# Rotary embedding from two half-sized component units instead of a product and its partner product

## The diff under test

The rows of a unit are chosen anew. A unit holds only first components (of two groups of heads in the second layer; of all keys and all queries in the first layer), and the next unit holds the second components. The partner products are gone. VectorE treats two units together: six operations for the two, reading both banks. The order of units within a batch becomes first, second (first half of the columns), first, second (second half). The lags between engines become 4 and 5 units instead of 3 and 4, and the stage uses 6 banks in turn. The rows of a run of units now go to more places in DRAM. In the first layer that makes eight stores of 16 partitions for each run of two units, where there were four of 32 partitions; in the second layer two stores of 64 partitions, where there was one of 128. There are as many runs as before.

```diff
-            units = [(b, job, half) for b in range(B) for job in jobs for half in range(2)]
+            units = [(b, job, half) for b in range(B) for group in jobs for half in range(2) for job in group]
...
-            WHOLES = 6 if stage is None else 5
-            PARTNERS = 2 if stage is None else 1
-            PARTNER = WHOLES
-            FIRST_LAG = 3
-            SECOND_LAG = 4
-            rot = lb("rot", [P, TURNS, BANK])
+            WHOLES = 6
+            FIRST_LAG = 4
+            SECOND_LAG = 5
+            rot = lb("rot", [P, TURNS, 2, BANK])
...
                             nc.tensor.matmul(whole(n), job["w"], job["x"](b, half), start=True,
                                              stop=True).then_inc(whole_projected, 1)
-                            if rope(n):
-                                wait(pe, partner_done, ropes(n) - PARTNERS + 1)
-                                nc.tensor.matmul(partner(n), job["w_partner"], job["x_partner"](b, half), start=True,
-                                                 stop=True).then_inc(projected, 1)
...
                         dve.wait_ge(whole_projected, n + 1)
...
+                        wait(dve, whole_added, 2 * (turn - TURNS + 1))
+                        times(one_sin, one, one_bias, sin).then_inc(crossed, 1)
+                        times(two_sin, two, two_bias, sin).then_inc(crossed, 1)
+                        dve.wait_ge(crossed, 2 * turn + 1)
+                        times(one, one, one_bias, cos).then_inc(whole_scaled, 1)
+                        dve.wait_ge(crossed, 2 * turn + 2)
+                        times(two, two, two_bias, cos).then_inc(whole_scaled, 1)
+                        dve.wait_ge(whole_scaled, 2 * turn + 1)
+                        nc.vector.tensor_tensor(one, one, two_sin, ALU.subtract).then_inc(whole_added, 1)
+                        dve.wait_ge(whole_scaled, 2 * turn + 2)
+                        nc.vector.tensor_tensor(two, two, one_sin, ALU.add).then_inc(whole_added, 1)
...
-                            for p0, np_, group, row0 in job["rows"]:
-                                dst = job["dram"].rearrange("g p d (j s) -> g p (d j) s", s=S)[
+                            for into, p0, np_, group, row0 in job["rows"]:
+                                dst = into.rearrange("g p d (j s) -> g p (d j) s", s=S)[
...
-                if n in (4, 8):
-                    self.normalize(act, n // 4 + 1)
+                if n in (3, 7):
+                    self.normalize(act, n // 4 + 2)
...
-                                rows=[(32 * g, 32, g, 0) for g in range(NG)])
-                cut_units(ph, [job("k", 2), job("q", 0)], local, ops, stage=stage)
+                                rows=[(parts_dram["first", "kq"[y]], 64 * y + 16 * g, 16, g, 16 * x)
+                                      for y in range(2) for g in range(NG)])
+                cut_units(ph, [(job(0, "first"), job(1, "second"))], local, ops, stage=stage)
...
+                def rotated(x, k, y, kind, w, rows):
+                    return dict(kind=kind, of_latents=x == "q", w=w, bias=None, tables=(cos, sin), x=rows,
+                                rows=[(parts_dram["second", x], 64 * m, 64, 2 * k + m, 32 + 64 * y) for m in range(2)])
...
-                cut_units(ph, [key_rope(0), query_latent] + [key_rope(g) for g in range(1, NG)] +
-                          [content("k", w_kdec, alternate_half(kv_t))] + [query_rope(g) for g in range(NG)] +
-                          [content("q", w_qdec, latent_rows(0))], local, ops, latents, stage)
+                cut_units(ph, [keys(0), [query_latent], keys(1), [content("k", w_kdec, alternate_half(kv_t))], queries(0),
+                               queries(1), [content("q", w_qdec, latent_rows(0))]], local, ops, latents, stage)
```

More of the change, by code:

```diff
@@ L769, in lb @@
                 return local.enter_context(nc.sbuf_tensor(ph + name, shape, dt))
-            units = [(b, job, half) for b in range(B) for job in jobs for half in range(2)]
+            units = [(b, job, half) for b in range(B) for group in jobs for half in range(2) for job in group]
             NU = len(units)
             TURNS = 2
-            WHOLES = 6 if stage is None else 5
-            PARTNERS = 2 if stage is None else 1
-            PARTNER = WHOLES
-            FIRST_LAG = 3
-            SECOND_LAG = 4
-            rot = lb("rot", [P, TURNS, BANK])
+            WHOLES = 6
+            FIRST_LAG = 4
+            SECOND_LAG = 5
+            rot = lb("rot", [P, TURNS, 2, BANK])
             parts = ops.parts
             whole_projected = sem(ph + "whole_projected")
-            projected = sem(ph + "projected")
             latents_copied = sem(ph + "latents_copied")
-            partner_done = sem(ph + "partner_done")
+            crossed = sem(ph + "crossed")
             whole_scaled = sem(ph + "whole_scaled")
@@ L794, in rope @@
             def rope(n):
-                return units[n][1]["kind"] == "rope"
+                return units[n][1]["kind"] in ("first", "second")
             def latent(n):
@@ L815, in halves, with run @@
                 return sum(latent(x) for x in range(n))
-            def pair(n):
-                return cuts(n) // 2
+            runs = [n for n in cut if units[n][2] == 0]
+            rows_of_run = [len(units[n][1]["rows"]) for n in runs]
+            def run(n):
+                b, job, _ = units[n]
+                return next(r for r, x in enumerate(runs) if units[x][0] == b and units[x][1] is job)
             def slot(n):
-                return pair(n) % PAIRS
-            ops.stores = [sum(len(units[n][1]["rows"]) for n in cut[2 * s::2 * PAIRS]) for s in range(PAIRS)]
+                return run(n) % PAIRS
+            ops.stores = [sum(rows_of_run[s::PAIRS]) for s in range(PAIRS)]
             def sent(n):
-                return sum(len(units[x][1]["rows"]) for x in cut[2 * slot(n):2 * pair(n):2 * PAIRS])
+                return sum(rows_of_run[slot(n):run(n):PAIRS])
             def whole(n):
                 return bank(n % WHOLES)
-            def partner(n):
-                return bank(PARTNER + ropes(n) % PARTNERS)
             def part(n, r):
@@ L875, in _ @@
                             stage.vector(dve, n)
-                        if not rope(n):
+                        if units[n][1]["kind"] != "second":
                             continue
                         b, job, half = units[n]
-                        turn = ropes(n)
+                        one, two = whole(n - 1), whole(n)
+                        turn = ropes(n) // 2
+                        two_sin, one_sin = rot[:, turn % TURNS, 0, :], rot[:, turn % TURNS, 1, :]
                         cos, sin = (x[:, half * BANK:(half + 1) * BANK] for x in job["tables"])
-                        bias, partner_bias = job["bias"]
@@ L882, in _ @@
-                        dve.wait_ge(whole_projected, n + 1)
[L883 to L899, removed]
+                        one_bias, two_bias = units[n - 1][1]["bias"], job["bias"]
+                        def times(out, x, bias, table):
+                            if bias is None:
+                                return nc.vector.tensor_tensor(out, x, table, ALU.mult)
+                            return nc.vector.scalar_tensor_tensor(out, x, bias, table, ALU.add, ALU.mult)
@@ L911, in _ @@
                                 act.wait_ge(whole_projected, users[-1] + 1)
-                                act.wait_ge(projected, ropes(users[-1] + 1))
                             nc.scalar.copy(latents[:, halves(n) % 2, :], whole(n)).then_inc(latents_copied, 1)
@@ L945, in _ @@
                             for s in range(PAIRS):
-                                stores = sum(len(units[x][1]["rows"]) for x in cut[2 * s:first_batch:2 * PAIRS])
-                                wait(sp, parts_out[s], stores * 16)
+                                wait(sp, parts_out[s], 16 * sum(rows_of_run[s:len(runs) // B:PAIRS]))
                         if n > cut[first_batch - 1]:
@@ L1039, in copy @@
                 nc.scalar.activation(self.xn_t[:, b, :], banks(self.TURN, self.TURN + 2), ACT.Identity,
-                                     bias=self.cols[:, 5:6], scale=self.cols[:, 4:5]).then_inc(self.xn_copied, 1)
+                                     bias=self.cols[:, 3:4], scale=self.cols[:, 2:3]).then_inc(self.xn_copied, 1)
             def scalar(self, act, n):
@@ L1070, in tensor @@
                     self.turn(pe, 0)
-                    self.there(pe, "keys")
+                    self.there(pe, "weights")
                     pe.wait_ge(self.xn_copied, 1)
                 if n == 1:
-                    self.there(pe, "rest")
+                    self.there(pe, "values")
                     self.values(pe, 0)
@@ L1111, in first_prepare @@
                 ops.parts = lb("parts", [P, PAIRS, 3, S], BF16)
-                w = {n: lb(n, [P, D]) for n in ("wq", "wq_partner", "wk", "wk_partner", "wv")}
```

(53 more changed lines are left out.)

## What the kernel has to compute

```python
# first layer, 8 dims per head: pairs (0,1), (2,3), ...
q = apply_rope((x_norm @ Wq + bq).reshape(B, S, H, hd).transpose(0, 2, 1, 3))
k = apply_rope((x_norm @ Wk + bk).reshape(B, S, H, hd).transpose(0, 2, 1, 3))
rot = jnp.stack([t0 * cos - t1 * sin, t0 * sin + t1 * cos], axis=-1)
...
# second layer, 32 rotated dims per head: pairs (i, i + 16)
k_rope = heads(x @ W_krope, ROPE_DIM)
q_rope = heads(q_c @ W_qrope, ROPE_DIM)
rot = jnp.concatenate([-x2, x1], axis=-1)
return x * cos[None, None, :, :] + rot * sin[None, None, :, :]
```

## Baseline

| what | value |
|---|---|
| median time | 2123.18 us (2121.37 to 2123.6, 3 runs) |
| profiled execution's own time | 2127.47 us |
| its span | 2125.4 us |
| first prepare stage | about 200 to 269 us of the span |
| second prepare stage | about 1222 to 1445 us |
| rotated units in all | 80 of 96 that are cut |
| busy over the span | TensorE 87%, VectorE 74%, ScalarE 62%, GpSimd 10% |

### Its profile

How to read it: one execution, slowest core, us unless ns; L and a number is a source line. 1 busy time by engine, 2 the same in 40 slices (tenths; PEclk the granted TensorE clock), 3 DMA queues, 4 the chain that set the end, 5 groups by cost and what they waited for, 6 DMA issues and landing times. The chain is left out here.

```text
span 2125.4 us, 31875 instructions
## 1 busy us (share of the span) xinstructions
PE 1847.4 (87%) x11023; PEld 804.5 (38%) x11023; DVE 1568.4 (74%) x2703; ACT 1307.6 (62%) x2667; POOL 213.8 (10%) x490
## 2 busy tenths in 40 slices
PE   2676789999999999988667499997999999999995
PEld 1454312222222222235445344432444444444454
DVE  6996689999999999952498676675666666666651
ACT  2443638888888888856344156663656566565652
POOL 3002610000000000010000311101000000000010
PEclk9777969999999999999878699996999999999996
DMA  2000411001001001000000126642333434343301
GB/s 53 1 1 30 125 45 29 22 24 43 22 26 41 22 27 40 6 5 12 1 1 0 38 91 202 236 157 88 98 111 107 129 106 122 94 118 110 112 8 52
DMA packets 61510, 135.86 MB, mean 64 GB/s; under 512 B 15149, under 2 KB 27782, under 8 KB 53658
## 3 DMA queue, kind: packets, MB, share of 16 engines
q1 hardware_dynamic: 54534, 130.89, 20.7%
q10 hardware_dynamic: 6816, 2.95, 0.6%
HBM read 88.42 MB, written 45.38 MB: 63 GB/s over the span
## 5 line engine op out<-in xcount | busy, mean ns | idle before, releaser
L1944 ACT ACTIVATE p_probs<-banks 128x512 f32<-128x512 f32 (+3 forms) x1792 | 876.0, 554 | 341.5 <-PE banks L1833 331.2
L1895 DVE TENSOR_REDUCE p_rowmax<-banks 128x1 f32<-128x1024 f32 x512 | 603.2, 1219 | 45.8 <-PE banks L1809 31.0
L1899 DVE CUSTOM_DVE_ANT_0 p_masked_scores<-banks,p_unmasked 128x896 f32<-128x896 f32 (+7 forms) x512 | 380.8, 757 | 215.1 <-issue 187.3
L1851 PE MATMUL banks<-p_probs,p_v 128*32 128x512 f32 (+3 forms) x3584 | 434.7, 561 | 6.0 <-ACT p_outs L1910 5.2
L1833 PE MATMUL banks<-second_q,second_k 120*128 120x512 bf16 (+7 forms) x1056 | 249.2, 330 | 4.6 <-ACT p_probs L1944 4.2
L1833 PE MATMUL banks<-first_q,first_k 51*128 51x512 bf16 x704 | 237.3, 385 | 5.5 <-ACT p_probs L1944 4.1
L1809 PE MATMUL banks<-first_k,first_q 48*128 48x512 bf16 x704 | 219.8, 401 | 13.7 <-PEq L838 8.3
L1833 PE MATMUL banks<-p_q,p_k 51*128 51x512 bf16 (+8 forms) x800 | 220.8, 348 | 0.0
L1809 PE MATMUL banks<-second_k,second_q 120*128 120x512 bf16 (+3 forms) x528 | 148.7, 341 | 15.1 <-DVE p_maxes L1899 10.3
L1809 PE MATMUL banks<-p_k,p_q 48*128 48x512 bf16 (+4 forms) x560 | 158.9, 358 | 1.6 <-DVE p_maxes L1899 1.2
L1833 PEld LDWEIGHTS banks<-first_q,first_k 51*128 51x128 bf16 x704 | 65.0, 94 | 218.0 <-ACT p_probs L1944 170.7
(11 more groups left out here) (218 smaller groups left out, 2294.9 us busy)
## 6 DMA issues: line engine op xcount, KB each, us to landing
second_q<-second_q_parts SPq DMA_DIRECT2D x66, 320.0 KB
second_k<-second_k_parts SPq DMA_DIRECT2D x66, 320.0 KB
second_k_parts<-p_parts SPq DMA_DIRECT2D x16, 768.0 KB, 3.9
second_q_parts<-p_parts SPq DMA_DIRECT2D x16, 768.0 KB, 3.5
p_q<-second_q_parts SPq DMA_DIRECT2D x30, 320.0 KB
p_k<-second_k_parts SPq DMA_DIRECT2D x30, 320.0 KB
attention_out<-p_outs SPq DMA_DIRECT2D x256, 18.0 KB
first_k_parts<-p_parts SPq DMA_DIRECT2D x16, 192.0 KB, 3.2
```

The source lines that it names most:

```text
L1851: last = nc.tensor.matmul(big[32 * j:32 * j + 32, OUT, c0:BANK], vs[g % SLOTS][:, kt, j, :], probs[:, n % PROBS, j, c0:BANK], start=(kt == ...
L1895: nc.vector.tensor_reduce(rowmax[:, x, at:at + 1], src[:, 0:w], AX.X, ALU.max, negate=True).then_inc(found, FOUND)
L1899: nc.vector.tensor_tensor_reduce(masked_scores[:, find_no(i, n) % FIND_SLOTS, 0:w], src[:, 0:w], unmasked[:, S - w:S], 1.0, NEG, ALU.add, ...
L1944: nc.scalar.activation(probs[:, n % PROBS, heads[u % HG], c0:BANK], big[:, score_bank(slot), c0:BANK], ACT.Exp, scale=scale).then_inc(exp_ ...
```

## Forecast, written ahead of the run

The prediction took TensorE to bound the second prepare stage (205 us busy of 223) and SyncE's issuing to end the first. It summed 2123 - 19 + 8 = 2112 us and predicted 2111 us, range 2093 to 2126 us.

## Measured

Slower: a run takes 3.5% more time than it did.

The changed kernel took 2198.74 us (2192.75 to 2199.16, 4 runs), against 2122.67 us before: a ratio of 1.035, 95% interval 1.033 to 1.037. It is 76 us slower. The profiled execution spans 2196.8 us.

What follows compares the result with a forecast made beforehand.

Steps and rivals of the forecast that it cites:

- The attention stages keep their times: Attention stages, most of the kernel's time: they get the same operands and should keep their times.
- The first prepare stage ends some 8 us later: End of the first prepare stage: 64 stores issued instead of 32, 24 more behind the first batch, add some 8 us.
- The products of the queries hide behind VectorE: Second prepare stage, queries: VectorE sets the pace, one unit in 2.09 us; 32 query units give about 3 us.
- TensorE binds the second stage: Second prepare stage: TensorE busy 205 us of 223; 32 key units give up to 0.9 us each, some 20 us net.
- the wait for two banks: Second prepare stage, keys: with the chores it eats part of the 0.9 us a unit, leaving some 20 us; not sized separately.
- the second term: Second prepare stage, query units: 32 of them give about 3 us, at 0.15 us a unit for waits spared on VectorE.
- The stores cost the second stage 4 us: Second prepare stage: slots for the parts come round a unit sooner, so 4 us is taken off for waits on stores.
- The work goes hand over hand between three engines: Slower side, second stage: saves only 10 us; with store costs the kernel ends at 2131 us; chance of slower 0.15.

## Afterwards

### Why the prediction was wrong

The main cause, outright: the second prepare stage took 293.3 us instead of 222.8, and this is 70.5 of the 71.4 us between the two profiles. It has two parts that hang together.

First, waits. In the stretches where keys are made, the stage's chores (transposes, latents, values) are issued at fixed unit numbers. With pairs, VectorE waits for two products and delivers two results at the end; with longer lags, TensorE subtracts later. TensorE, in order, stood at a chore for VectorE (4.2 us in one place), and VectorE then stood 10.5 us for the second product behind another chore. These stretches grew from 133.3 to 165.4 us, and TensorE's idle time in them from 11.5 to 39.4 us. With nothing changed but the chores one unit later, and ScalarE's copies that answer to them, they took 131.8 us, and the kernel 2143.9 us instead of 2198.7. With VectorE taking units one by one and the old lags together they took 134.7 us; either of the two alone left 153 to 158 us.

Second, the clock. The four stretches where queries are made grew from 89.5 to 127.9 us; 3.3 us of that are SyncE's, which issues twice as many stores and ends later behind the others. For the rest TensorE's granted clock was 0.50, 0.66, 0.66 and 0.54 of 2.4 GHz, as means of full and half. At half clock a unit costs TensorE 2.97 us, more than VectorE's 2.09 us of before. Within one program (the chores one unit later) the same ten units took 19.7 us at full and 31.3 us at half clock. In the changed kernel a second, useless product for each query unit brought the first such stretch from 0.50 to 0.97 of the clock and from 31.3 to 26.0 us, and the kernel 16 us down (one time). So more work for TensorE kept the clock up there. The partner products alone are not what held it before: with only them taken out of the kernel before, three of the four query stretches stayed at 1.00, and the last fell to 0.50. Nor did the waits alone bring it down: in the changed kernel with every rotated product of the stage doubled, the key stretches still took 161 us, and the first three query stretches were at 1.00. In the changed kernel both came together, less work and the new waits.

The Trainium skill, page "TensorE: Matmul & The Clock Gate", section "HAM oscillation — how this bites in real kernels", tells the like of a kernel whose matmuls pause for a DMA, so that each piece of work starts at the low clock. The trace agrees in part. Two of the four query stretches were at half clock from their start, behind key stretches in which TensorE was idle for 10.3 and 9.4 us. The other two, behind as much idle time (10.1 and 9.6 us), began at full clock and fell where TensorE waited 0.7 and 1.4 us around a chore. Section "What's actually happening" of that page ties the clock to how busy TensorE has been. The trace doesn't bear this out when busy is read off the records: 31.12 us busy of 31.34 at half clock throughout, and there the measurement decides.

Point by point:

- The attention stages keep their times: right. The parts behind the two prepare stages differ by -3.2 and -2.4 us. The first of them took 953.0 us before, and 949.4 us in a run of the old structure in which nothing ahead of the second prepare stage had been changed, so -3.2 us is within what executions differ by.
- The first prepare stage ends some 8 us later, because SyncE has more stores to issue: near in size, and SyncE's stores are what ended last. It was 6.6 us; a store of 16 partitions takes 0.46 us to issue. In two runs with the old lags put back the stage was 2.9 and 1.4 us shorter, from its first product to its end, so the number of stores isn't all of it.
- The products of the queries hide behind VectorE, and three operations for two units at a time spare it waits, some 3 us in all: right in size at full clock, 19.7 us for ten units against 20.9, but not in its cause. With the partner products alone taken out of the kernel before, the same units took 19.96 us, so most of it came from the products that were said to be hidden. (0.15 us a unit for 32 units is also 4.8 us and not 3.)
- TensorE binds the second stage, so 32 key units give back up to 0.9 us each, less what the chores and the wait for two banks eat, some 20 us in all: this is the step that failed. That wait was sized at about 9 us (32 times 0.9, less 20). Instead of 20 us saved, the key stretches took 32.1 us more, with 27.9 us more of idle time on TensorE. A part of the shortfall has nothing to do with the new structure: with the partner products alone taken out of the kernel before, TensorE's busy time in the key stretches fell by 17.0 us, its idle time rose by 9.4, and they gained 7.7 us. The kernel stayed at 2124.7 us. The Trainium skill, page "Perfetto Trace Analysis", section "Identifying the Most-Contended Engine", warns that the share of time in which matmuls run is not a good measure of how near TensorE is to its peak. The trace agrees: TensorE was busy 20.5 of 20.9 us in a stretch which VectorE paced.
- The clock was put at nothing: durations at 2.4 GHz were carried over to a TensorE with less work and more waits. It is the second term that failed. The query stretches took 38.4 us more instead of 3 less, all but 3.3 us of it in stretches at half clock for two thirds of their time or more.
- The stores cost the second stage 4 us, by waits for slots: ScalarE's waits for stores sum to 4.0 us after the change, and the list of waits of before has none. Whether they lie on the path isn't shown. SyncE's issues at the end of the stage, 3.3 us, were left out.
- The work goes hand over hand between three engines: this was named as the way to the slower side, but priced at a saving of 10 us instead of 19; it was 32 us of loss in the key stretches, and the fall of the clock with it was not priced at all.

Open remains what exactly lets the clock fall or return in the query stretches. With units one by one and the old lags the key stretches were back to their length and it was still at 0.71 to 0.85 in the first three query stretches; in the old structure without partner products, with the new order, it was at 0.92 to 1.00 there. Banks, smaller stores, the order of halves and where VectorE puts its products stand between the two, and weren't tried one by one.

### What to carry to other kernels

Work that an engine does for nothing, in the shadow of another, may still help to hold its clock: before taking it out, look at the granted clock by stretch and price TensorE's path at half clock too. When units are regrouped or lags change, move everything that is issued at fixed unit numbers with them, and look at whether a chore now stands between two results that a consumer needs together. A single undone part may show nothing where two parts make a wait together; undo them in pairs before calling either innocent.

### What the runs showed of the hardware

- TensorE stayed at half clock through a stretch of 31.3 us in which its records show it busy 99 to 100% of the time (64-row float32 products and 128-row bfloat16 subtractions, 2.97 us a unit).
- With one more product of 512 columns a unit, over all 128 rows, the clock of such a stretch rose from 0.50 to 0.97: more work took 5.3 us less.
- In the second and the third query stretch after the change the product of a unit took 1.12 us for five units, and 2.07 us from the chore on at which TensorE had waited 1.4 us.
- Issuing a store took SyncE 0.46 us for 16 partitions and 0.55 to 0.62 us for 32 in the first prepare stage, so halving a store saved little of its issue.
